# Combining experts' rows in rounds of two tiles, with the last normalisation on ScalarE and stores of 256 KB

## What was changed

`combine` works in 8 rounds of two tiles. ScalarE computes `final = z * rstd + offset`, and VectorE adds `x1` to a round's tiles after the statistics of the next round, between its last step before the square root and its first step behind it. After the last round it adds at once. Each round has its own store of 256 KB.

```diff
--- before.py
+++ after.py
@@ -1510,6 +1510,8 @@
 
 def combine(nc, dram, keep):
 
+    IN_ROUND = 2
+    ROUNDS = TT // IN_ROUND
     with ExitStack() as ctx:
         def sb(name, shape, dt=F32):
             return ctx.enter_context(nc.sbuf_tensor(name, shape, dt))
@@ -1527,9 +1529,11 @@
         offset = sb("offset5", [P, TT])
         final = sb("final5", [P, TT, D])
 
-        gathered = [sem(f"gathered{b}") for b in range(B)]
+        gathered = [sem(f"gathered{r}") for r in range(ROUNDS)]
         var_ready = sem("var_ready5")
         root_ready = sem("root_ready5")
+        offset_ready = sem("offset_ready5")
+        normalised = sem("normalised5")
         out_ready = sem("out_ready5")
         stored = sem("stored5")
         dve_step = sem("dve_step5")
@@ -1541,21 +1545,32 @@
             for t in range(TT):
                 for k in range(TOPK):
                     pool.indirect_dma_start(y[:, t, k, :], None, dram["expert_rows"],
-                                            bass.IndirectOffsetOnAxis(keep["slots"][:, k, t:t + 1], 0)).then_inc(gathered[t // TS], 16)
+                                            bass.IndirectOffsetOnAxis(keep["slots"][:, k, t:t + 1], 0)).then_inc(gathered[t // IN_ROUND], 16)
 
         @block.scalar
         def _(act):
-            for b in range(B):
-                at = slice(b * TS, (b + 1) * TS)
-                act.wait_ge(var_ready, b + 1)
+            def root_of(r):
+                at = slice(r * IN_ROUND, (r + 1) * IN_ROUND)
+                act.wait_ge(var_ready, r + 1)
                 act.activation(root[:, at], spread[:, at], ACT.Sqrt, bias=keep["eps"][:, 0:1], scale=1.0 / D).then_inc(root_ready, 1)
+
+            def normalise(r):
+                act.wait_ge(offset_ready, r + 1)
+                for t in range(r * IN_ROUND, (r + 1) * IN_ROUND):
+                    last = act.activation(final[:, t, :], keep["z"][:, t, :], ACT.Identity, bias=offset[:, t:t + 1], scale=rstd[:, t:t + 1])
+                last.then_inc(normalised, 1)
+
+            for r in range(ROUNDS):
+                root_of(r)
+                normalise(r)
 
         @block.sync
         def _(sp):
-            for b in range(B):
-                sp.wait_ge(out_ready, b + 1)
-                sp.dma_start(dram["out"][b].rearrange("(t p) d -> p t d", p=P), final[:, b * TS:(b + 1) * TS, :]).then_inc(stored, 16)
-            sp.wait_ge(stored, 16 * B)
+            out = dram["out"].rearrange("b (r t p) d -> (b r) p t d", p=P, t=IN_ROUND)
+            for r in range(ROUNDS):
+                sp.wait_ge(out_ready, r + 1)
+                sp.dma_start(out[r], final[:, r * IN_ROUND:(r + 1) * IN_ROUND, :]).then_inc(stored, 16)
+            sp.wait_ge(stored, 16 * ROUNDS)
 
         @block.vector
         def _(dve):
@@ -1567,10 +1582,16 @@
                 ins.then_inc(dve_step, 1)
                 dve.wait_ge(dve_step, done[0])
 
-            for b in range(B):
-                tiles = range(b * TS, (b + 1) * TS)
-                at = slice(b * TS, (b + 1) * TS)
-                dve.wait_ge(gathered[b], 16 * TOPK * TS)
+            def add_x1(r):
+                at = slice(r * IN_ROUND, (r + 1) * IN_ROUND)
+                dve.wait_ge(normalised, r + 1)
+                dve.tensor_tensor(final[:, at, :], final[:, at, :], keep["x1"][:, at, :], ALU.add).then_inc(out_ready, 1)
+
+            for r in range(ROUNDS):
+                tiles = range(r * IN_ROUND, (r + 1) * IN_ROUND)
+                at = slice(r * IN_ROUND, (r + 1) * IN_ROUND)
+                b, first = divmod(r * IN_ROUND, TS)
+                dve.wait_ge(gathered[r], 16 * TOPK * IN_ROUND)
                 for k in range(TOPK):
                     for t in tiles:
                         last = dve.scalar_tensor_tensor(keep["z"][:, t, :], y[:, t, k, :], keep["shares"][:, t, k:k + 1], keep["z"][:, t, :],
@@ -1586,15 +1607,14 @@
                 dve.tensor_scalar(mean[:, at], mean[:, at], 0.5, None, ALU.mult)
                 link(dve.tensor_tensor(apart[:, at], apart[:, at], apart[:, at], ALU.mult))
                 dve.scalar_tensor_tensor(spread[:, at], apart[:, at], D / 4.0, spread[:, at], ALU.mult, ALU.add).then_inc(var_ready, 1)
-                dve.wait_ge(root_ready, b + 1)
+                if r:
+                    add_x1(r - 1)
+                dve.wait_ge(root_ready, r + 1)
                 link(dve.reciprocal(rstd[:, at], root[:, at]))
 
                 link(dve.scalar_tensor_tensor(offset[:, at], mean[:, at], -1.0, rstd[:, at], ALU.mult, ALU.mult))
-                link(dve.tensor_tensor(offset[:, at], offset[:, at], keep["shift"][:, b, :], ALU.add))
-                for t in tiles:
-                    last = dve.tensor_scalar(final[:, t, :], keep["z"][:, t, :], rstd[:, t:t + 1], offset[:, t:t + 1], ALU.mult, ALU.add)
-                link(last)
-                dve.tensor_tensor(final[:, at, :], final[:, at, :], keep["x1"][:, at, :], ALU.add).then_inc(out_ready, 1)
+                dve.tensor_tensor(offset[:, at], offset[:, at], keep["shift"][:, b, first:first + IN_ROUND], ALU.add).then_inc(offset_ready, 1)
+            add_x1(ROUNDS - 1)
 
 
 def program(nc, dram):
```

## The program it belongs to

```python
def _layernorm(x, axis=-1, eps=1e-05):
    m = jnp.mean(x, axis=axis, keepdims=True)
    v = jnp.var(x, axis=axis, keepdims=True)
    return (x - m) / jnp.sqrt(v + eps)
...
    h = x + attention(rmsnorm(x, ln1_w), wq, wk, wv, wo)
    return h + moe(rmsnorm(h, ln2_w), gate_w, w1, w2, w3)
...
    x = L0_attn_X
    x = x + _layernorm(_L0_attn_ref(_layernorm(x, axis=-1), ...), axis=-1)
    x = x + _layernorm(_L0_ffn_ref(_layernorm(x, axis=-1), ...), axis=-1)
    return x
```

## Baseline

| what | us |
|---|---|
| median of the runs | 1492.43 |
| profiled execution, time | 1492.56 |
| profiled execution, span | 1490.5 |
| first gather starts on GpSimd | 1435.33 |
| one gather on GpSimd, then idle | 0.95 + 0.30 |
| last gather starts on GpSimd | 1473.97 |
| its rows have landed | 1477.94 |
| VectorE's last instruction starts | 1485.98 |
| that instruction lasts | 1.23 |

### One profiled run, no edit

How to read it: one execution, slowest core, us unless ns; L and a number is a source line. 1 busy time by engine, 2 the same in 40 slices (tenths; PEclk the granted TensorE clock), 3 DMA queues, 4 the chain that set the end, 5 groups by cost and what they waited for, 6 DMA issues and landing times. The chain is left out here.

```text
span 1490.5 us, 29121 instructions
## 1 busy us (share of the span) xinstructions
PE 1286.4 (86%) x8576; PEld 1067.9 (72%) x8576; DVE 825.6 (55%) x2217; ACT 830.5 (56%) x2120; POOL 641.8 (43%) x645
## 2 busy tenths in 40 slices
PE   5784899999999999999999995506999999999940
PEld 3552577777777777777777774505999999999940
DVE  3564355555555555455555552505777777777737
ACT  3434476666666666666666663205666666666610
POOL 3332776767667676676766751070000000000034
PEclk9796799999999999999999998557999999999975
DMA  8000211110111101111111110055666666666414
GB/s 290 1 1 17 89 51 43 37 46 25 50 36 42 41 30 50 36 42 36 35 50 36 28 30 21 1 185 178 213 213 204 197 201 218 200 207 215 137 58 123
DMA packets 117091, 138.37 MB, mean 93 GB/s; under 512 B 7488, under 2 KB 102464, under 8 KB 117056
## 3 DMA queue, kind: packets, MB, share of 16 engines
q1 hardware_dynamic: 113984, 129.55, 27.1%
q0 software_dynamic: 3072, 8.39, 1.7%
HBM read 119.30 MB, written 18.61 MB: 93 GB/s over the span
## 5 line engine op out<-in xcount | busy, mean ns | idle before, releaser
L982 DVE CUSTOM_DVE_ANT_0 ps<-ps,causal 128x256 f32<-128x256 f32 (+3 forms) x512 | 247.0, 510 | 216.9 <-PE ps L766 209.1
L853 ACT ACTIVATE probs<-ps,shift 128x256 f32<-128x256 f32 (+3 forms) x512 | 267.0, 529 | 131.4 <-DVE shift L982 123.9
L1543 POOL DMA_INDIRECT y<-expert_rows,slots x32 | 31.4, 981 | 435.6 <-PEq L1513 426.2
L1380 PE MATMUL ps<-rowsT_high,w_high 128*128 128x256 f32 x736 | 211.1, 287 | 4.5 <-DVE w_low L1471 4.5
L1380 PE MATMUL ps<-rowsT_low,w_high 128*128 128x256 f32 x736 | 209.3, 284 | 0.0
L1380 PE MATMUL ps<-rowsT_high,w_low 128*128 128x256 f32 x736 | 209.2, 284 | 0.0
L765 PE MATMUL ps<-k_high,q_parts 128*128 128x256 f32 (+3 forms) x512 | 183.0, 371 | 0.0
L788 PE MATMUL ps<-ident,probs 128*128 128x128 f32 x1280 | 181.3, 276 | 1.4 <-ACT probs L853 1.1
L1471 DVE TENSOR_TENSOR w_low<-w_raw,w_high 128x512 fp32r<-128x512 f32 x276 | 180.7, 685 | 0.0
L798 PE MATMUL ps<-probsT,v 128*64 128x256 f32 x1280 | 166.9, 389 | 0.9 <-DVE probsT L999 0.5
L788 PEld LDWEIGHTS ps<-ident,probs 128*128 128x128 f32 x1280 | 144.1, 141 | 27.6 <-issue 18.8
(11 more groups left out here) (188 smaller groups left out, 2708.6 us busy)
## 6 DMA issues: line engine op xcount, KB each, us to landing
w_raw<-in_w SPq DMA_DIRECT2D x69, 1024.0 KB, 4.9
scales<-row_scales SPq DMA_DIRECT2D x128, 128.0 KB, 3.2
wq_raw<-in_wq SPq DMA_DIRECT2D x32, 256.0 KB, 2.8
rows<-slot_rows SPq DMA_DIRECT2D x23, 256.0 KB, 4.9
expert_rows<-result SPq DMA_DIRECT2D x23, 256.0 KB, 4.8
slot_rows<-zeros SPq DMA_DIRECT2D x5, 1024.0 KB, 10.6
wkv_raw<-in_wkv SPq DMA_DIRECT2D x16, 256.0 KB, 2.7
x<-in_x SPq DMA_DIRECT2D x4, 512.0 KB, 6.4
```

Source lines behind the costliest of these rows:

```text
L853: act.activation(probs[:, u % 2, h, 0:n], ps[:, SCORES + h, 0:n], ACT.Exp, bias=shift[:, u % 2, h:h + 1], scale=-1.0, accum_out=total[:, p ...
L982: dve.tensor_tensor_reduce(bank, bank, causal[:, S - n:S], -float(HD) ** -0.5, -NEG, ALU.add, ALU.min, shift[:, u % 2, h:h + 1]).then_inc( ...
L1380: last = pe.matmul(ps[:, UP + m % 4, at:at + BLK], parts[x][a][:, par, c, m * P:(m + 1) * P], rowsT[b][:, par, c * BLK:(c + 1) * BLK], sta ...
```

## Measured

Change in run time: -0.26%.

The changed kernel takes 1488.6 us, the median of 10 runs, and the kernel before 1492.95 us, the median of 10 runs beside them. The ratio is 0.9974, with a 95% interval from 0.9962 to 0.9987. That is 4.35 us by the medians, and between 1.9 and 5.7 us by the interval.

What follows compares the result with a forecast made beforehand. The prediction took GpSimd's gathers to bound the last 56 us, with the last landing and the work behind it setting the end. Savings of 2.05 + 0.9 + 0.9 = 3.85 us gave 1488.6 us, between 1486.8 and 1490.9.

Steps and rivals of the forecast that it cites:

- multiply-adds, 8 to 4: In the last round on VectorE, the multiply-adds, twice 1.7 us, were to halve, saving 1.7 us.
- statistics, 4 to 2: In the last round on VectorE, the statistics were to halve from 1.42 to about 0.7 us, saving 0.7 us.
- steps on small columns: In the last round, the steps on small columns were to stay as they were, a change of 0.
- late addition beside the root: In the last round, the previous round's addition, about 0.65 us, beside the 0.31 us square root, was to lose 0.35 us.
- normalisation, VectorE to ScalarE: In the last round, ScalarE's two tiles at about 1.08 us were to replace VectorE's 1.39 us, saving 0.3 us.
- last addition: At the end of the last round on VectorE, the addition of `x1` was to halve, saving 0.6 us.
- store, 512 to 256 KB: At the kernel's end, the 256 KB store was to land in 2.1 against 3.0 us, saving 0.9 us.
- stream of gathers up to the last landing: On GpSimd before the last landing, the change was to leave the gathers as they are, a change of 0.
- Work behind the last landing: After the last gather lands, VectorE's 9.3 us round was to shorten by 2.05 + 0.9 us, before the store's saving.
- The gathers stay as they are: In the last 56 us, GpSimd's gathers, one every 1.25 us, were to be left unchanged by the change.
- VectorE keeps up with the gathers: In each round of two tiles, VectorE's work of about 4.5 us was to fit the 5.0 us of four gathers.
- The rival with a load at each change between root and normalisation: ScalarE reloading its table, 1.28 us each, was to make rounds about 5.4 us and time 1494 us; chance of slower 0.03.

## Looking back

### Why the prediction was right in its time and wrong in one term

The forecast was 1488.6 us, and 1488.6 was measured. The main cause is the one it named: when the last gather has landed, less work stands before the end. From that landing to VectorE's end it was 9.27 us before and is 6.33 in the changed kernel, and from there to the span's end 3.29 and 2.57 us. Together that is 3.66 us. The stream of gathers, from the first one's start to the last one's landing, became 1.08 us longer, so that the stage gained 2.58 us. That the number was met exactly is luck.

| term | forecast, us | measured, us |
|---|---|---|
| multiply-adds, 8 to 4 | 1.7 | 1.58 |
| statistics, 4 to 2 | 0.7 | 0.65 |
| steps on small columns | 0 | 0.05 |
| late addition beside the root | -0.35 | -0.16 |
| normalisation, VectorE to ScalarE | 0.3 | 0.28 |
| last addition | 0.6 | 0.54 |
| store, 512 to 256 KB | 0.9 | 0.72 |
| stream of gathers up to the last landing | 0 | -1.08 |
| sum | 3.85 | 2.58 |

- **Work behind the last landing.** 2.95 us were forecast and 2.94 measured, since nearly every term was a count of instructions of unchanged form. The late addition (`x1` added to the round before, now beside the square root) cost 0.16 us where 0.35 were forecast: from the start of the variance's last step to the start of the reciprocal it was 0.52 us, with the root alone, and is 0.68 with the addition. The root's wait already held two hand-overs between engines, which the addition now covers as well.

- **The gathers stay as they are.** The forecast counted nothing for them, and this step failed. The gathers are the same instructions, but from the first one's start to the last one's they took 39.88 us before and 40.82 in the changed kernel. With VectorE, ScalarE and the stores idle the same 32 gathers took 38.78 us. A gather that begins while VectorE adds `x1` waits for the addition's end. There are eight additions now, not four, and they stand elsewhere among the gathers: one gather began inside an addition before (1.60 us), three do now (1.36, 1.36, 1.42 us). Against 0.95 us that is 0.65 us before and 1.29 now. The rest of the loss stands in gathers that begin inside a multiply-add of VectorE: four of 1.00 to 1.11 us before, 0.40 over in all, and six of 1.00 to 1.19 us now, 0.70 over. The two together make the 0.94 us. The prediction had no term for VectorE's work holding up GpSimd.

- **VectorE keeps up with the gathers.** Right. A round was put at 4.5 us and takes 4.36 when VectorE is made to wait for all gathers first and nothing holds it up, under the 5.0 us of four gathers. This is what the move to ScalarE buys together with the late addition, and it isn't the 0.3 us of its own term. With the same rounds of two and the same small stores, but the normalisation on VectorE and the addition in its own round, a round took 5.8 us, VectorE fell behind by about 4 us, and the time was 1491.94 us, the same as before (ratio 0.9999, from 0.9989 to 1.001). With ScalarE's normalisation but rounds of four and stores of 512 KB it was slower than before (1.0014, from 1.0001 to 1.0027), as 10.65 us stood behind the last landing. About 0.5 of the 1.4 us between the two rounds is the late addition's (0.61 us in its own round, about 0.1 beside the root), an estimate from the traces; the two moves were not run apart. The gain needs both the rounds of two and the lighter round; neither has any of it alone. Cutting only the last round of the kernel before in two also gave nothing that can be measured (0.9994, from 0.9984 to 1.0004), as VectorE was still busy with the round in front.

- **The table load.** The rival with a load at each change between root and normalisation (1494 us) did not happen. The changed kernel's trace has one load of 1.28 us, at 1432.37, ahead of the first gather, and none in the eight rounds; the kernel before has the same load, at 1434.59. The Trainium skill, "ScalarE activation tables: per-element evaluation and per-set limits", section "What a function is on this engine", says that two functions in different sets are one load of 1283 ns apart and that two in one set need no switch; the trace agrees on the time, with 1.28 us for the load.

- **The store.** 0.9 us was forecast by landing times (3.0 and 2.1 us), and 0.72 measured at the end of the span. With the four stores of 512 KB put back in the changed kernel the distance from VectorE's end to the span's end was 3.27 us again. By these, 256 KB more cost 0.7 us, and by an estimate (2.57 - 0.7) 1.9 us would be left at no size. The Trainium skill, "DMA: Bandwidth & Descriptors", section "Anatomy of one DMA — SWDGE (gpsimd) path", fits its measurements with a fixed 2.0 us plus the bytes at 436 GB/s; these stores are issued by SyncE, and the trace comes near it (256 KB in 0.7 us are 370 GB/s).

The forecast of 3.85 us lies close to the 4.35 of the medians, but the stage gained only 2.58 us. All of these lie within the 1.9 to 5.7 us of the interval. That the median came out at the very number forecast owes something to scatter: the first gather started 2.2 us earlier in the changed kernel's profiled execution, behind unchanged instructions, and between 1432.73 and 1436.72 us in the eight traces of these two kernels and their variants. How much of the difference between 2.6 and 4.35 us is real was not settled.

### What to carry to other kernels

Where a stream of transfers feeds rounds of work, the end is the last landing plus all that the working engine still owes at that moment; shorter rounds help only if one round is shorter than the transfers that feed it, all the way to the end. Moving work to another engine may buy little in the last round and yet be what lets the rounds shrink, so the two have to be priced together. And check what VectorE runs while GpSimd issues gathers: in the changed kernel that cost 2.0 of 40.8 us (against 38.8 with VectorE idle).

### What the runs showed of the hardware

A gather's issue on GpSimd takes 0.95 us, and then 0.30 pass to the next. When it begins while VectorE runs an addition of `x1`, it ends 0.82 us after the addition's end, whatever that takes. Here two lines each of before and of the kernel with ScalarE in rounds of four, from their timelines:

```profile
1455.14 1.23 DVE L1597 TENSOR_TENSOR final<-final,x 128x1024 f32<-128x1024 f32 x1
1455.58 1.60 POOL L1543 DMA_INDIRECT y<-expert_rows,slots  x1 [0.30 <-issue]
```

```profile
1472.85 1.22 DVE L1588 TENSOR_TENSOR final<-final,x 128x1024 f32<-128x1024 f32 x1
...
1473.04 1.85 POOL L1547 DMA_INDIRECT y<-expert_rows,slots  x1 [0.30 <-issue]
```

The additions end at 1456.37 and 1474.07, the gathers at 1457.18 and 1474.89: 0.81 and 0.82 us later. In the changed kernel the addition's end at 1448.68 and the gather's at 1449.51 are 0.83 us apart. With the addition replaced by a multiplication by 1.0 of the same tile (one input, 0.42 us) the gather still ended 0.82 us after it.

The multiply-adds, with two inputs and 0.48 us each, do the same. In the changed kernel the first of four starts at 1449.62 and ends at 1450.11, and the gather that began inside it ends at 1450.93, 0.82 us later:

```profile
1449.62 1.80 DVE L1597 SCALAR_TENSOR_TENSOR z<-y,shares,z 128x256 f32<-128x256 f32 x4 [0.47 <-DMA y<-expert_rows,slots]
1449.81 1.12 POOL L1547 DMA_INDIRECT y<-expert_rows,slots  x1 [0.30 <-issue]
```

Read one by one in the seven traces in which VectorE works beside the gathers, every gather that began later than 0.10 us after the start of an addition, a multiply-add or the multiplication, and earlier than 0.13 us before its end, ended 0.81 to 0.83 us after that end. A gather that began in the last 0.13 us kept its 0.95 us, but for one that met the next multiply-add: 0.13 is what 0.95 leaves when 0.82 still has to run. Of those that began in a multiply-add's first 0.09 us ten kept their 0.95 us and two were held; seven of the ten multiply-adds beside the former lasted 0.50 to 0.55 us, so there it seems to be VectorE that was held.

The statistics hold no gather. In the kernel with rounds of two all on VectorE a gather began 0.17 us into the first of two, 0.26 us before its end, and took 0.94 us:

```profile
1459.99 0.75 DVE L1591 BATCH_NORM_STATS2 stats<-z 128x6 f32<-128x256 f32 x2
1460.16 0.94 POOL L1545 DMA_INDIRECT y<-expert_rows,slots  x1 [0.30 <-issue]
```

The Trainium skill, "SBUF — State Buffer", section "SBUF: two separate sides", says that VectorE and GpSimd share a pair of ports under an exclusive lock, which an instruction of VectorE takes in a 2-port mode or, against a GpSimd operation that reads SBUF, with two SBUF inputs. The additions and multiply-adds fit the second case, and the multiplication, which takes 0.42 us where the addition takes 0.68 over the same 512 elements, fits the first; which mode it ran in no trace here shows. The same section has a blocked transfer go on about 115 ns after VectorE's end; the gathers here end 0.82 us after it, as the rest of a gather's own 0.95 us has still to run.
